# The input of a gated channel kernel laid out in four stripes of 512 KB per tile

**Profiler page.** How to read it: one execution, slowest core, us unless ns; L and a number is a source line. 1 busy time by engine, 2 the same in 40 slices (tenths; PEclk the granted TensorE clock), 3 DMA queues, 4 the chain that set the end, 5 groups by cost and what they waited for, 6 DMA issues and landing times.

```text
span 204.0 us, 1280 instructions; the slowest of 8 cores (201.4 to 204.0 us)
## 1 busy us (share of the span) xinstructions
PE 147.9 (72%) x354; PEld 71.7 (35%) x354; DVE 72.5 (36%) x82; ACT 73.0 (36%) x89; POOL 4.9 (2%) x11
## 2 busy tenths in 40 slices
PE   1002439999999999999999945999999999700000
PEld 0000434445445444644544415344544454200000
DVE  5920010425233395223329602034339385400000
ACT  0076389752300899700096743200194000000000
POOL 8100000000000000000000000000000000000000
PEclk9999999999999998888888885688888888865555
DMA  5999999999999999999989999999998999999996
GB/s 167 263 302 315 331 341 341 334 347 341 324 353 347 341 334 349 369 349 363 326 210 315 299 315 334 385 373 342 344 347 312 336 369 384 342 357 352 329 355 239
DMA packets 8968, 67.19 MB, mean 329 GB/s; under 512 B 770, under 2 KB 770, under 8 KB 4866
## 3 DMA queue, kind: packets, MB, share of 16 engines
q1 hardware_dynamic: 8960, 67.11, 95.8%
q10 hardware_dynamic: 2, 0.00, 0.0%
HBM read 33.55 MB, written 33.55 MB: 329 GB/s over the span
## 4 chain that ended last, share of the span: by engine, by line
DMA 46%; PE 32%; ACT 4%; issue 2%; DVE 2%; SPq 0%; ACTq 0%; DVEq 0%
DMA out<-img 30%; PE att L382 28%; DMA img<-x 17%; ACT sum_junk L230 3%; PE z_left L356 1%; DVE img L304 1%; PE z_left L351 1%; PE z_right L372 1%; PE z_left L364 1%; ACT prob L242 0%; SPq L155 0%; DVE left_rep L285 0%; DVE prob L297 0%; ACT tanh_q L237 0%; DVE half_q L290 0%
## 5 line engine op out<-in xcount | busy, mean ns | idle before, releaser
L382 PE MATMUL att<-img,prob 128*128 128x512 f32 x256 | 132.2, 681 | 1.0 <-DVE prob L297 1.0
L382 PEld LDWEIGHTS att<-img,prob 128*128 128x128 f32 x256 | 54.6, 217 | 68.7 <-issue 68.7
L304 DVE SCALAR_TENSOR_TENSOR img<-att,img 128x1024 f32<-128x1024 f32 x32 | 39.2, 1224 | 73.8 <-PE att L382 73.8
L230 ACT ACTIVATE sum_junk<-img 128x2048 bf16<-128x2048 f32 x32 | 61.1, 1909 | 11.7 <-DMA img<-x 9.7
L351 PE MATMUL z_left<-band_q,left_rep 128*128 128x256 f32 x16 | 6.5, 521 | 23.6 <-DVE left_rep L285 23.6
L248 ACT ACTIVATE gain<-z_right,half_bias 128x2 f32<-128x2 f32 x4 | 1.0, 262 | 55.9 <-PE z_right L372 55.9
L319 DVE TENSOR_SCALAR img<-img,gain 128x4096 f32<-128x4096 f32 x8 | 18.5, 2350 | 0.4
L351 PEld LDWEIGHTS z_left<-band_q,left_rep 128*128 128x128 f32 x16 | 3.6, 248 | 26.6 <-issue 26.5
L285 DVE TENSOR_SCALAR left_rep<-ones,left_sum 128x128 f32<-128x128 f32 x8 | 2.6, 343 | 18.0 <-ACT sum_junk L230 18.0
L356 PEld LDWEIGHTS z_left<-left_rep,band_q 128*128 128x128 f32 x32 | 6.2, 271 | 0.5
L237 ACT ACTIVATE tanh_q<-z_left,half_bias 128x258 f32<-128x258 f32 x4 | 1.9, 476 | 11.7 <-PE z_left L356 11.7
(11 more groups left out here) (18 smaller groups left out, 13.3 us busy)
## 6 DMA issues: line engine op xcount, KB each, us to landing
img<-x SPq DMA_DIRECT2D x16, 2048.0 KB, 30.8
out<-img SPq DMA_DIRECT2D x32, 1024.0 KB, 6.0
taps_row<-conv ACTq DMA_DIRECT2D x1, 0.0 KB
```

What stands on the lines that cost most here:

```text
L230: nc.scalar.activation(sum_junk[:, :], img[:, n % SLOTS, FIRST_TILE[side] + t, s * SUM:(s + 1) * SUM], ACT.Copy, accum_out=into[:, t, s:s ...
L304: nc.vector.scalar_tensor_tensor(xl, att[:, (n * G + g) % GBUF], 1.0, xl, ALU.add, ALU.mult)\
L382: att_mm = nc.tensor.matmul(att[:, group % GBUF, d, :], prob[:, n % 2, c, d * P:(d + 1) * P], img[:, n % SLOTS, c, g * GC:(g + 1) * GC], s ...
```

**Starting point.**

| what | value |
| --- | --- |
| time, median of 3 runs | 207.04 us (207.01 to 207.3) |
| the profiled execution, its own time | 205.65 us |
| its span on the slowest core | 204.0 us |
| PE, DVE, ACT busy | 72%, 36%, 36% of the span |
| DMA packets | 8968, 67.19 MB, mean 329 GB/s |
| read and written in device memory | 33.55 MB each |
| chain that ended last | DMA 46%, PE 32%, ACT 4% |

**Task.**

```python
N, C, H, W = x.shape                       # 32, 512, 64, 64, float32
xl, xr = jnp.split(x, 2, axis=1)           # 256 channels each
g = jnp.mean(xl, axis=(2, 3))
q = sigmoid(conv1d(g, w_q, b_q))           # 5 taps along the channels
qk = softmax((q[:, :, None] * q[:, None, :]).reshape(N, -1)).reshape(N, Ch, Ch)
att = einsum('npc,ncd->ndp', value, qk)    # value: xl, pixels by channels
x1 = xl * att
al = sigmoid(conv1d(jnp.mean(xr, axis=(2, 3)), w_loc, b_loc))
x2 = xr * al + xr
return concatenate([x1, x2], axis=1) + x
```

**Modification.** In device memory the input is now `[image, tile, stripe, partition, pixel]` with 1024 pixels to a stripe, without a pad. A tile is four stripes of 512 KB, one after the other, and in a stripe the 128 channels follow one another, 4 KB each. A load still brings one tile to the same place on chip, now in pieces of 4 KB. The stores, the output with its padded rows, and all compute stay as they were.

```diff
+STRIPE = 1024
...
-    N, P, ROW = x.shape
+    N, P, ROW = out.shape
...
-    x_t = x[:, :, 0:TILES * HW].rearrange("n p (t c) -> n t p c", t=TILES)
+
+    x_t = x.rearrange("n t s p c -> n t p s c")
...
-                        sp.dma_start(img[:, n % SLOTS, tile, lo:hi], x_t[n, tile, :, lo:hi]).then_inc(done, 16)
+                        sp.dma_start(img[:, n % SLOTS, tile, lo:hi].rearrange("p (s c) -> p s c", c=STRIPE),
+                                     x_t[n, tile, :, lo // STRIPE:hi // STRIPE]).then_inc(done, 16)
...
-    x = dram("x", [images, PARTITIONS, row], "ExternalInput")
+    x = dram("x", [images, channels // PARTITIONS, height * width // STRIPE, PARTITIONS, STRIPE], "ExternalInput")
...
-    rows = np.zeros((x.shape[0], PARTITIONS, row + ROW_PAD), x.dtype)
-    rows[:, :, :row] = x.reshape(x.shape[0], tiles, PARTITIONS, -1).swapaxes(1, 2).reshape(-1, PARTITIONS, row)
+    stripes = np.ascontiguousarray(x.reshape(x.shape[0], tiles, PARTITIONS, -1, STRIPE).swapaxes(2, 3))
```

More of the change, by code:

```diff
@@ L432 @@
     row = tiles * x.shape[2] * x.shape[3]
-    rows = np.zeros((x.shape[0], PARTITIONS, row + ROW_PAD), x.dtype)
-    rows[:, :, :row] = x.reshape(x.shape[0], tiles, PARTITIONS, -1).swapaxes(1, 2).reshape(-1, PARTITIONS, row)
-    in_maps = [{"x": rows[core * images:(core + 1) * images], "conv": conv} for core in range(NCORES)]
+    stripes = np.ascontiguousarray(x.reshape(x.shape[0], tiles, PARTITIONS, -1, STRIPE).swapaxes(2, 3))
+    in_maps = [{"x": stripes[core * images:(core + 1) * images], "conv": conv} for core in range(NCORES)]
     result = run_bass_kernel_spmd(nc, in_maps, core_ids=list(range(NCORES)))
```

**After the run.** Run time went up by 1.7%.

With the striped input the kernel takes 210.91 us (median of 6 runs, 210.01 to 211.53) against 207.17 us before (206.76 to 207.72). The ratio is 1.0172, 95% interval 1.0148 to 1.0195: slower by about 3.6 us.

The account below looks back on a forecast made before the run. The prediction took DMA transfers to bound the kernel from end to end. With no price per piece and address effects nearly cancelling, 207.0 less about 0.5 gave 206.5 us, between 202.5 and 211.0.

Parts of the forecast that it names:

- slightly faster more likely than slower: For the whole kernel: faster 0.42, within 0.2% 0.20, slower 0.38.
- The kernel is bound by its transfers: End to end, queue q1 fills 95.8% of the 16 DMA engines' span; TensorE's 72% leaves room.
- the chain of waits is mostly DMA: In the kernel's chain of waits, DMA was said to make up most; no size was given.
- only the loads' time per byte can move the end: Bytes, issues and queue order stay alone, so only the DMA time per byte of the loads can change the end.
- A piece has no visible price: On the DMA engines, 4 KB stores at about 185 ns against loads at 194 bound the cut's price near zero.
- The 10 ns per piece: In the loads, a fixed price on each of 384 more pieces per engine would make 3.8 us; rows show none.
- The order of addresses: In the loads, piece placement could gain 5 us at the stores' 355 GB/s or lose 5 us, nearly cancelling.
- a small gain in the opening 20 us: At the first loads, running at 272 then 303 GB/s with engines full, the new placement gains about 0.5 us.
- The strongest way to the other side: In the loads, power-of-two distances meet in the same part of device memory; loads fall by 3%, making 210 us.

**Why the prediction was wrong.**

The forecast was 206.5 us with 202.5 to 211.0 around it, slightly faster more likely than slower. The kernel became 1.72% slower (210.91 against 207.17 us), inside the range but on the other side.

**The main cause is the size of the pieces.** The loads come in 8,192 pieces of 4 KB in place of 2,048 of 16 KB, and each piece has a fixed time on its DMA engine. Where loads run alone, the shortest common piece took 611 ns for 16 KB, 309 ns for 8 KB, 159 ns for 4 KB and 84 ns for 2 KB: about 37.7 ns for each KB and 8.5 ns once per piece. Per 4 KB that is 159.0 in place of 152.8 ns. The 12 opening loads are 384 times 4 KB on each engine, 6.2 x 384 = 2.4 us, and the engines are full all the while (a share of 0.97 to 1.00 from 20 to 82 us). With pieces of 4 KB in nearly the old rows the kernel took 1.06% longer (209.56 against 207.39 us, 2.2 us), and with stripes whose pieces have 256 bytes between them 1.07% longer; no kernel with 4 KB pieces came under that. Pieces of 2 KB in the old rows cost 8.4 us. The two effects can be laid side by side: against the kernel before, the cut in nearly the old rows gave 1.0106, the dense tile with uncut pieces 1.0060, and the change, which has both, 1.0172. The single losses add up to 1.66 of the 1.72%.

**The rest is the place.** The dense tile with uncut pieces cost 0.6%, 1.1 to 1.3 us. From the change's 1.0172 to 1.0107 with 256 bytes after each piece, so that the stripes are 544 KB and no longer 512 KB apart, is 0.65%, also some 1.3 us. That the powers of two are the reason isn't shown: two other kernels that end them gained nothing clear, the stripes with gaps of 128 bytes (1.0142, but with half the pieces off a multiple of 256 bytes) and the dense tile with gaps of 512 bytes (1.0067 against 1.0060 without).

Point by point:

- *The kernel is bound by its transfers, the chain of waits is mostly DMA, and only the loads' time per byte can move the end.* The first and the last held. The chain was misread: DMA had 46% of it, the largest part but not most, and TensorE 32%. After the change the opening 25.1 MB came 2.9 us later (79.6 against 76.7 us, mean of the cores), of 3.4 us at the end; the closing stores ran at 348 and 353 GB/s, against 348 and 345.
- *A piece has no visible price: 4 KB stores ran at 355 GB/s of full share and 16 KB loads at 337, 185 against 194 ns per 4 KB on an engine.* This step failed. Rates of two kinds of transfer were compared, and the mean of the loads carried more waiting (39.8 ns per 4 KB above the shortest, against some 23 ns in the closing 4 KB stores) that hid the price. The records of the kernel before had it: its shortest 4 KB store took 159 ns and its 16 KB load 611, which is 152.8 per 4 KB. The 10 ns per piece that the forecast put as a case, and dropped, was close to the 8.5 ns. Worked through at 8.5 it gives 3.3 us for the 384 pieces that all 16 loads add on each engine, of which 2.2 us showed. That the 3.8 us of the dropped case lie beside the measured 3.6 is chance, as the size made only 2.2 of them. The forecast put this term at nothing, and it was the largest, about 2.2 of the 3.6 us.
- *The order of addresses gives as likely as it takes, with a small gain in the opening 20 us.* This step failed too, by the smaller term. A gain at the start isn't shown: 4.19 MB were in after 14.8 us against 15.1, but single cores lay between 14.2 and 15.4 us after and between 14.6 and 15.8 us before, and core 6 ran at 248 GB/s against 272 from 5 to 10 us. After the start the place took: the dense tile with uncut pieces was 0.6% slower.
- *The strongest way to the other side, powers of two meeting in device memory, 3% off the loads' rate, 210 us.* The time came near by luck: the place made some 1.3 of the 3.6 us, with powers of two as one candidate, and the size of the pieces, which this case left out, made the rest.

The long wait of SyncE at the issue of the loads, which moved the first store from 40.9 to 63.1 us and takes 30% of the chain, is not the cause: the store waited behind the loads in either kernel (it landed at 83.7 and 89.3 us), and the DMA engines were full. Nor is TensorE's clock: in the kernel before, cores at a mean of 0.81 took 202.2 and 202.5 us and cores at 0.88 took 202.1 to 203.7.

The Trainium skill, DMA: Bandwidth & Descriptors, Why small descriptors are slow, tells of a fixed overhead for each packet and gives its weight for pieces of 256 bytes. The trace agrees that there is one, and the shortest common piece of 4 KB takes 159.0 ns, against 152.8 ns per 4 KB of a 16 KB piece. The Trainium skill, DMA: Bandwidth & Descriptors, Latency and other measured facts, advises to pad a row pitch of a large power of two by a few KiB, or to lay tiles out contiguously. The runs bear out the first in part: 1.0172 with stripes 512 KB apart and 1.0107 with 544 KB, but 1.0142 with 528 KB. The contiguous tile was 0.6% slower than padded rows of 66 KB, and there the measurement decides.

What stays open is the exact share. The rows cut with gaps of 128 bytes had half their pieces off a multiple of 256 bytes, so their 2.2 us may hold some of that. Between the two dense layouts without gaps, 1.0060 and 1.0172, the size is worth 1.1%, as in the rows; between the two with gaps, 1.0067 with 16 KB and 1.0107 with 4 KB, it is worth only 0.4%, give or take 0.5 by their intervals. And four 4 KB pieces 16 KB apart in a row, each at a multiple of 256 bytes, cost 3.3%, so a place can cost more than the size does. Several of these comparisons go across sessions and chips, each by its own ratio to the kernel before. Why a given place makes the loads wait isn't shown by any run.

**What to carry to other kernels.**

Where the transfer engines are full, price a new layout by pieces as well as bytes: read the shortest time of each piece size from the packet records, not the mean rate of another kind of transfer. At 2 KB that price was still too low, as the engines also idled. A dense input is no gain by itself: rows of 66 KB with pieces of 16 KB beat every dense or striped arrangement that was tried. In this kernel a long wait of the issuing engine, with 30% of the chain, cost nothing while its queue kept the DMA engines full.

**What the runs showed of the hardware.**

- The shortest common DMA piece took 84, 159, 309 and 611 ns for 2, 4, 8 and 16 KB. With 2 KB in the rows with gaps, the engines also fell to a share of 0.94 to 0.95 in the loads. By an estimate from these, the 16 engines at 611 ns for 16 KB would move 16 x 16,384 / 611 = 429 GB/s; with all cores at work they moved 337 to 343. The Trainium skill, HBM Reference, Specifications (TRN2), has about 425 GB/s for a core that streams alone and about 358 for each of two that share a memory. The 337 to 343 here lie a little under the second; no run here had a core alone.
- Four 4 KB pieces that lie 16 KB apart in one row of 66 KB cost 3.3%, and four that lie 4.1 KB apart in such a row 1.1%. The two differ only in the order of the pieces in the row and in where its 2 KB of pad lie, which puts half the pieces of the second off a multiple of 256 bytes.
- The load issues block: with 512 pieces of 4 KB to a load, the 12 opening issues lasted until 63 us, and with 128 pieces of 16 KB until about 24 us.
- The cores' spans lay 4.2 to 6.5 us apart in the six runs after the change, and 2.1 to 4.0 us with stripes 528 KB apart. In 28 runs of the kernel before they lay 1.2 to 5.9 us apart, so the spread after the change is at most a little wider.
